# Merging the first table and constant transfers, issuing the first query weights from ScalarE, and fewer filler matmuls

**Profile.** One profiled execution on the slowest core, in us unless ns is written; L12 is line 12 of the kernel. 1 busy time (PEld: TensorE's weight loads), 2 busy tenths in 40 slices (PEclk: granted clock), 3 DMA queues, 4 the chain that ended last, 5 costly groups with the idle time before them and its releaser, 6 DMA issues.

```text
span 279.0 us, 7592 instructions; the slowest of 8 cores (276.7 to 279.0 us)
## 1 busy us (share of the span) xinstructions
PE 258.2 (93%) x2632; PEld 174.6 (63%) x2632; DVE 216.9 (78%) x561; ACT 193.8 (69%) x354; POOL 164.2 (59%) x182
## 2 busy tenths in 40 slices
PE   7599989999999999999999999999999999799696
PEld 6245666676666667567567576577576566467474
DVE  4279888897897897897897897897897797885633
ACT  6346748769786777777768768768768758567641
POOL 8357946448658558467467467467468565447000
PEclk9689999999999999999999999999999999999999
DMA  4960570741740641633623724703714802301400
GB/s 123 250 179 0 127 215 4 160 165 32 169 143 22 135 173 40 155 149 68 176 84 83 175 88 93 220 14 80 204 60 96 226 7 61 93 2 33 103 11 12
DMA packets 18327, 29.51 MB, mean 106 GB/s; under 512 B 3312, under 2 KB 5616, under 8 KB 18288
## 3 DMA queue, kind: packets, MB, share of 16 engines
q1 hardware_dynamic: 17856, 28.85, 38.8%
q10 hardware_dynamic: 432, 0.16, 0.2%
HBM read 17.07 MB, written 0.13 MB: 62 GB/s over the span
## 4 chain that ended last, share of the span: by engine, by line
PE 44%; DVE 21%; issue 14%; ACT 10%; POOL 5%; DMA 3%; SPq 1%; DVEq 1%; ACTq 0%; POOLq 0%
PE proj L1304 18%; PE turn L1290 9%; PE score L1351 5%; DVE on L925 4%; ACT sq L551 3%; DMA wqkv<-in_Wqkv_dram 3%; ACT L621 3%; PE turn L1490 2%; DVE rcos L866 2%; PE mix L1380 2%; POOL qkr L434 2%; DVE rsin L875 2%; PE stats L1424 2%; DVE den L910 2%; POOL rcos L427 2%
## 5 line engine op out<-in xcount | busy, mean ns | idle before, releaser
L1304 PE MATMUL proj<-wqkv,x_attn 128*128 128x512 f32 x144 | 78.9, 632 | 5.6 <-DMA wqkv<-in_Wqkv_dram 3.4
L427 POOL TENSOR_TENSOR rcos<-rcos,rsin 128x512 f32<-128x512 f32 x24 | 30.5, 1270 | 27.2 <-DVE rsin L875 23.4
L443 POOL TENSOR_TENSOR rsin<-q_raw,tables 128x512 f32<-128x512 f32 x24 | 30.5, 1272 | 22.7 <-ACT q_raw L558 22.7
L866 DVE TENSOR_TENSOR rcos<-proj,tables 128x512 f32<-128x512 f32 x48 | 32.9, 687 | 12.7 <-PE proj L1304 12.0
L551 ACT ACTIVATE sq<-proj 128x512 f32<-128x512 f32 x48 | 28.5, 598 | 15.9 <-DVE rsin L875 7.5
L450 POOL TENSOR_TENSOR rcos<-rcos,rsin 128x512 f32<-128x512 f32 x24 | 30.5, 1273 | 11.4 <-DVE root_h L836 9.7
L457 POOL TENSOR_TENSOR qkr<-rcos,rnorm 128x512 f32<-128x512 f32 x24 | 25.1, 1045 | 17.9 <-DVE rnorm L845 11.5
L581 ACT ACTIVATE k<-turn 64x512 f32<-64x512 f32 x48 | 28.3, 590 | 6.5 <-PE turn L1290 5.8
L1380 PEld LDWEIGHTS mix<-v,pT 128*32 128x32 f32 x768 | 19.8, 109 | 18.7 <-issue 9.6
L852 DVE TENSOR_REDUCE ssum<-sq 128x16 f32<-128x1024 f32 x24 | 29.2, 1218 | 2.5 <-issue 1.4
L1304 PEld LDWEIGHTS proj<-wqkv,x_attn 128*128 128x128 f32 x144 | 22.3, 193 | 13.9 <-issue 12.7
(11 more groups left out here) (116 smaller groups left out, 468.3 us busy)
## 6 DMA issues: line engine op xcount, KB each, us to landing
wqkv<-in_Wqkv_dram SPq DMA_DIRECT2D x36, 256.0 KB, 4.1
v<-vn SPq DMA_DIRECT2D x72, 128.0 KB, 2.4
wo<-in_Wo_dram SPq DMA_DIRECT2D x12, 256.0 KB, 4.4
v<-vn SPq DMA_DIRECT2D x36, 64.0 KB, 2.0
w<-in_W_dram SPq DMA_DIRECT2D x6, 342.0 KB, 4.8
w<-in_W_dram SPq DMA_DIRECT2D x6, 192.0 KB, 4.4
rotary<-in_rotary_dram SPq DMA_DIRECT2D x2, 96.0 KB, 7.6
wT<-in_wqkvT_dram SPq DMA_DIRECT2D x1, 192.0 KB, 6.2
```

The source lines that it names most:

```text
L427: nc.gpsimd.tensor_tensor(rcos[:, h, K], rcos[:, h, K], rsin[:, h, K], ALU.add).then_inc(k_added[h], 1)
L443: nc.gpsimd.tensor_tensor(halves(rsin[:, h, Q]), halves(q_raw[:, h])[:, :, ::-1, :], rotary_table(u, Q, 1), ALU.mult).then_inc(q_rotated_s ...
L866: nc.vector.tensor_tensor(halves(rcos[:, h, i]), halves(proj_bank[i][:, :]), rotary_table(u, i, 0), ALU.mult).then_inc(rotated_cos[i][h], 1)
L1304: nc.tensor.matmul(proj_bank[h if i == V else i][:, :], x_attn[:, tokens(u)], wqkv[:, layer(u) % 2, h, i], start=True, stop=True).then_inc ...
```

**Old kernel.**

- time, median of 3 (range): 280.43 us (279.73 to 280.8)
- the profiled execution's own time: 280.82 us
- its span, slowest core (all cores): 279.0 us (276.7 to 279.0)
- TensorE busy, matmuls: 258.2 us, 93%
- VectorE busy: 216.9 us, 78%
- ScalarE busy: 193.8 us, 69%
- GpSimd busy: 164.2 us, 59%
- SyncE's queue of transfers (q1): 17856 packets, 28.85 MB
- ScalarE's queue of transfers (q10): 432 packets, 0.16 MB

**Task.**

```python
def attn_layer(x, Wqkv, qs, ksc, Wo):
    q, k, v = split_heads(x @ Wqkv)
    q = l2norm(q) * qs
    k = l2norm(k) * ksc
    freqs, scale = rotary_tables(n)
    cos, sin = (jnp.cos(freqs), jnp.sin(freqs))
    q = q * cos * scale + rotate_half(q) * sin * scale
    k = k * cos / scale + rotate_half(k) * sin / scale
    return merge_heads(local_attention(q, k, v)) @ Wo

xn = _layernorm(x)
y = xn
for i in range(6):
    y = attn_layer(shift_tokens(y), Wqkv[i], q_scale[i], k_scale[i], Wo[i]) + y
    y = ffn_layer(shift_tokens(y), ln_g[i], ln_b[i], W1[i], b1[i], W2[i], b2[i]) + y
return x + block_attention(xn, Wq, bq, Wk, bk, Wv, bv) + y
```

**Change tried.** The scales of all layers now lie behind the rotary angles in one array in DRAM, already copied to every partition, so that angles and first scales of a kind (keys, queries) come in one transfer instead of two; the block mask and the value bias are one constant, `rows0`, with a semaphore of its own, instead of two. The first half's query weights and the query tables are issued from ScalarE's queue right behind the identity, ahead of ScalarE's first activation. SyncE's first loads are now x, K of half 0, key tables, K and Q of half 1, V of both. Five fillers of TensorE between its first projections are taken out: three of 512 columns and two of 256.

```diff
...
@@ -109,8 +118,7 @@
         w1 = sb("w1", [P, DEPTH, 2, NF, PART])
         w2 = sb("w2", [P, DEPTH, NF, DIM])
         vectors = sb("vectors", [P, VECTORS])
-        rotary = sb("rotary", [P, 2, TILES, 3 * DIM_HEAD // 2])
-        scales = sb("scales", [P, 2, DEPTH, DIM_HEAD])
+        rotary = sb("rotary", [P, 2, ANGLES + DEPTH * DIM_HEAD])
         tables = sb("tables", [P, DEPTH, 2 * COS_SIN, TILES, DIM_HEAD])
         ident = sb("ident", [P, P])
         ident16 = sb("ident16", [P, P], BF16)
@@ -120,9 +128,8 @@
         windows16 = sb("windows16", [P, TILES, CHEADS, 2 * WINDOW], BF16)
 
 
-        blocks = sb("blocks", [P, P])
+        rows0 = sb("rows0", [P, 2, P])
         wT = sb("wT", [P, 3, DIM])
-        bv = sb("bv", [P, DIM])
         xc0 = sb("xc0", [P, SEQ])
         sq0 = sb("sq0", [P, SEQ])
         veps0 = sb("veps0", [P, TILES])
...
@@ -330,23 +335,20 @@
                                  values.broadcast_to([WINDOW, n, HALF])).then_inc(done, 16)
 
             sp.dma_start(acc[:, :], x_d).then_inc(loaded_x, 16)
-            for h in range(2):
-                for i, v in enumerate((ks_d, qs_d)):
-                    sp.dma_start(wqkv[:, 0, h, i], wqkv_d[0, h][:, i]).then_inc(loaded_wqkv[0][i][h], 16)
-                    if h == 0:
-                        sp.dma_start(scales[:, i, 0:1], v[0:1].partition_broadcast(P)).then_inc(loaded_rotary[i], 16)
-                        sp.dma_start(rotary[:, i], rotary_d[:, i]).then_inc(loaded_rotary[i], 16)
+            for h, i in ((0, K), (1, K), (1, Q)):
+                sp.dma_start(wqkv[:, 0, h, i], wqkv_d[0, h][:, i]).then_inc(loaded_wqkv[0][i][h], 16)
+                if h == 0:
+                    sp.dma_start(rotary[:, i, 0:ANGLES + DIM_HEAD], rotary_d[:, i, 0:ANGLES + DIM_HEAD]).then_inc(loaded_rotary[i], 16)
             for h in range(2):
                 sp.dma_start(wqkv[:, 0, h, V], wqkv_d[0, h][:, V]).then_inc(loaded_wqkv[0][V][h], 16)
             sp.dma_start(wT[:, :, :], wqkvT_d).then_inc(loaded_first, 16)
-            sp.dma_start(blocks[:, :], blocks_d).then_inc(loaded_first, 16)
-            sp.dma_start(bv[:, :], bv_d.partition_broadcast(P)).then_inc(loaded_first, 16)
+            sp.dma_start(rows0[:, :, :], rows_d).then_inc(loaded_rows, 16)
             for h in range(2):
                 load_wo(0, h)
             load_w1(0)
             load_w2(0)
-            for i, v in enumerate((ks_d, qs_d)):
-                sp.dma_start(scales[:, i, 1:DEPTH], v[1:DEPTH].partition_broadcast(P)).then_inc(loaded_scales, 16)
+            for i in (K, Q):
+                sp.dma_start(rotary[:, i, ANGLES + DIM_HEAD:], rotary_d[:, i, ANGLES + DIM_HEAD:]).then_inc(loaded_scales, 16)
 
             for u in range(UNITS):
                 t, l = u % TILES, layer(u)
@@ -407,8 +409,9 @@
                 kind, first, n, at, scale = ((i * COS_SIN, 0, 2, 0, 0), (i * COS_SIN + 1, 0, 1, low, low),
                                              (i * COS_SIN + 1, low, 1, 2 * low, 0))[part]
                 out = tables[:, l, kind, :, first:first + n * low].rearrange("p t (a d) -> p t a d", a=n)
-                own = rotary[:, i, :, at:at + low].rearrange("p t (a d) -> p t a d", a=1)
-                by = scales[:, i, l:l + 1, scale:scale + n * low].rearrange("p o (a d) -> p o a d", a=n)
+                own = rotary[:, i, 0:ANGLES].rearrange("p (t a d) -> p t a d", t=TILES, a=3)[:, :, at // low:at // low + 1]
+                scale += ANGLES + l * DIM_HEAD
+                by = rotary[:, i, scale:scale + n * low].rearrange("p (o a d) -> p o a d", o=1, a=n)
                 nc.gpsimd.tensor_tensor(out, own.broadcast_to([P, TILES, n, low]), by.broadcast_to([P, TILES, n, low]),
                                         ALU.mult).then_inc(tables_ready[part][i], 1)
 
@@ -471,7 +474,7 @@
                 nc.gpsimd.tensor_tensor(rstd0[:, t:t + 1], veps0[:, t:t + 1], minus_half[:, 0:1],
                                         ALU.pow).then_inc(rstd0_ready, 1)
             for i in (K, Q):
-                pool.wait_ge(loaded_rotary[i], ROTARY)
+                pool.wait_ge(loaded_rotary[i], 16)
                 for part in (*COSINES, *SINES):
                     table(0, i, part)
 
@@ -631,6 +634,8 @@
 
 
             act.dma_start(ident[:, :], identity_d).then_inc(loaded_ident, 16)
+            act.dma_start(wqkv[:, 0, 0, Q], wqkv_d[0, 0][:, Q]).then_inc(loaded_wqkv[0][Q][0], 16)
+            act.dma_start(rotary[:, Q, 0:ANGLES + DIM_HEAD], rotary_d[:, Q, 0:ANGLES + DIM_HEAD]).then_inc(loaded_rotary[Q], 16)
             act.wait_ge(zeroed, 1)
             nc.scalar.activation(unused[:, 0:1], minus_half[:, 0:1], ACT.Exp).then_inc(tables_warm, 1)
 
@@ -1008,15 +1013,16 @@
 
             def first_values():
                 dve.wait_ge(v0_done, 1)
-                dve.wait_ge(loaded_first, FIRST)
+                dve.wait_ge(loaded_rows, 16)
                 nc.vector.tensor_tensor(v0, by_tile(stat_bank[:, 0:SEQ]),
-                                        bv[:, :].rearrange("p (o c) -> p o c", o=1).broadcast_to([P, TILES, DIM]),
+                                        rows0[:, 1:2].broadcast_to([P, TILES, DIM]),
                                         ALU.add).then_inc(v0_ready, 1)
 
             def first_below_peak():
                 dve.wait_ge(s0_done, 1)
+                dve.wait_ge(loaded_rows, 16)
                 nc.vector.tensor_tensor(s0, by_tile(mix_bank[:, 0:SEQ]),
-                                        blocks[:, :].rearrange("p (o c) -> p o c", o=1).broadcast_to([P, TILES, P]),
+                                        rows0[:, 0:1].broadcast_to([P, TILES, P]),
                                         ALU.add).then_inc(s0_masked, 1)
                 dve.wait_ge(s0_masked, 1)
                 nc.vector.tensor_reduce(peak0[:, :], s0, AX.X, ALU.max, negate=True).then_inc(peak0_done, 1)
@@ -1454,7 +1460,7 @@
 
             def first_project():
                 pe.wait_ge(xn0_ready, TILES)
-                pe.wait_ge(loaded_first, FIRST)
+                pe.wait_ge(loaded_first, 16)
                 for i in range(2):
                     last = nc.tensor.matmul(ffn_bank[:, i * SEQ:(i + 1) * SEQ], wT[:, i], xn0[:, :], start=True, stop=True)
                 last.then_inc(qk0_done, 1)
@@ -1512,20 +1518,16 @@
 
             project(0, 0, Q, (-1, 0, K))
             project(0, 0, K, (-1, 0, K))
-            keep_busy(2, HALF)
+            keep_busy(1, HALF)
             project(0, 1, K, (0, 0, K))
-            keep_busy(1, HALF)
             project(0, 1, Q, (0, 0, Q))
             first_project()
-            keep_busy(1, HALF)
             project(0, 0, V, (0, 1, K))
             first_score()
             mask(0, 0)
             project(1, 0, K, (0, 0, V))
-            keep_busy(1, 2 * P)
             turn_keys(0, 0, (-1, 0, K))
             project(0, 1, V, (0, 1, Q))
-            keep_busy(1, 2 * P)
             turn_queries(0, 0, (0, 0, K))
             project(1, 0, Q, (0, 1, V))
             turn_queries(0, 1, (0, 0, Q))
@@ -1695,15 +1697,15 @@
         f0, fs = f * PART, min(PART, MLP - f * PART)
         b1[:fs, :, :, f] = a["L0_ffn_b1"].reshape(DEPTH, 2, MLP)[:, :, f0:f0 + fs].transpose(2, 0, 1)
         w2[:fs, :, f] = a["L0_ffn_W2"][:, f0:f0 + fs].transpose(1, 0, 2)
+    scales = np.stack([a["L0_ffn_k_scale"], a["L0_ffn_q_scale"]]).reshape(2, DEPTH * DIM_HEAD)
     columns = {"ln_g": a["L0_ffn_ln_g"].T, "ln_b": a["L0_ffn_ln_b"].T, "b2": a["L0_ffn_b2"].T,
                "b1": b1.reshape(P, -1), "bqk": np.stack([a["L0_attn_bq"], a["L0_attn_bk"]], 1)}
     return {
         "wqkvT": np.stack([a[f"L0_attn_W{n}"].T for n in "qkv"], 1),
         "vectors": np.concatenate([columns[n] for n in VEC], 1),
-        "bv": a["L0_attn_bv"],
+        "rows": np.stack([first_mask().astype(f32), np.broadcast_to(a["L0_attn_bv"], (P, DIM))], 1),
         "Wqkv": wqkv,
-        "q_scale": a["L0_ffn_q_scale"],
-        "k_scale": a["L0_ffn_k_scale"],
+        "rotary": np.concatenate([rotary_angles().reshape(P, 2, ANGLES), np.broadcast_to(scales, (P, 2, DEPTH * DIM_HEAD))], 2),
         "Wo": a["L0_ffn_Wo"].reshape(DEPTH, 2, PAIRS, P, DIM).transpose(3, 0, 1, 2, 4),
         "W1": w1.reshape(P, DEPTH, 2, NF, PART),
         "W2": w2,
```

More of the change, by code:

```diff
@@ L30 @@
 NF = -(-MLP // P)
+ANGLES = TILES * 3 * DIM_HEAD // 2
 PART = -(-MLP // NF)
@@ L53, with rotary_angles @@
 VECTORS = sum(n for _, n in VEC.values())
-def shape_constants():
+def rotary_angles():
     f = np.float32
@@ L69, in shape_constants, with first_mask @@
     tables = np.stack([np.concatenate(t, -1) for t in ((ck, -sk, sk), (cq, -sq, sq))], 1)
-    rotary = tables.reshape(TILES, P, 2, 3 * DIM_HEAD // 2).transpose(1, 2, 0, 3)
+    return tables.reshape(TILES, P, 2, 3 * DIM_HEAD // 2).transpose(1, 2, 0, 3)
+def first_mask():
+    b = np.arange(P) // BLOCK
+    return np.where(b[:, None] == b[None, :], 0.0, MASKED)
+def shape_constants():
+    f = np.float32
     r, j = np.arange(P)[:, None], np.arange(2 * WINDOW)[None, :]
```

(13 more changed lines are left out.)

**Predicted.** The prediction took one late transfer, the first query weights, to set the order of the first 25 us. Earlier projections (-2.4 us) and full clock (-2.0) sum to -4.4; 0.9 given back leaves -3.5: 276.9 us, range 274.9 to 279.6.

**Effect.** The edit saved 0.58% of the run time.

| | before | after |
|---|---|---|
| time, median (range) | 280.54 us (279.73 to 280.8) | 278.76 us (278.51 to 278.91) |
| ratio, 95% interval | | 0.9942 (0.9923 to 0.9961) |
| the profiled execution's own time | 280.82 us | 278.51 us |
| span of the slowest core | 279.0 us (core 2) | 276.7 us (core 3) |
| spans of all cores | 276.7 to 279.0 us | 274.7 to 276.7 us |

The account below looks back on a forecast made before the run.

Parts of the forecast that it names:

- the first step: First 25 us: the query weights, landing 8.61 us after issue, go out second on ScalarE's queue, so their wait vanishes.
- the full clock: First two projections: if TensorE's gap is short enough, they take about 1.7 us instead of 3.75, another -2.0 us.
- ScalarE's two extra transfer issues: Ahead of ScalarE's own work: two issues of 0.41 us bring x_attn's first tile about 0.7 us later, near 8.6 us.
- the forecast 8.9: Start of the first projections: near 8.9 us instead of 11.35, worth -2.4 us.
- 0.9 us given back: VectorE's waits on later weights: transfers crowd at the engines' limit (0.98 busy), so 0.9 us of the gain is returned.
- the query weights being there before x_attn: Start of the projections: query weights, sent second on ScalarE's queue with fewer and larger transfers around, land before x_attn.
- the five removed fillers: Between the first projections: 3.4 us of fillers, paying little by themselves since VectorE's and GpSimd's chain sets that stretch.
- the feared way to a slower kernel: Without fillers TensorE gaps awaiting turned keys, its clock falls, ScalarE's delay adds: 282.3 us; chance of slower 0.08.

**Why the prediction was wrong in size.**

The direction was right, and so was the first step, that the wait for the query weights would go; the gain was 1.8 us (ratio 0.9942, which is 1.6 us) instead of 3.5.

**Main cause: TensorE didn't get its full rate back.** The prediction held that without the wait for the query weights the first two projections would run at the full clock, in 1.7 us instead of 3.75, and took 2.0 us for that. On the slowest core they took 3.76 us after the change. No wait stands ahead of them now, but TensorE was at the lower rate when they came: a float32 matmul of 128 columns took 0.77 us at 8.51 us, where it took 0.46 us at 6.77 us before the change. At the very start it had idled 1.85 us, from 3.82 to 5.67 us. With two more filler matmuls in that gap, and the first matmul behind it at the same 5.67 us, all eight cores did the projections in 1.98 or 1.99 us, and the kernel took 277.3 us (ratio to before 0.9881, interval 0.9856 to 0.9907, against 0.9942, 0.9923 to 0.9961). So the lower rate costs about 1.7 us, the size of what was missing. (In it are 0.46 us by which the projections start earlier on the slowest core, as the short matmuls ahead of them are faster too.) The Trainium skill, page TensorE: Matmul & The Clock Gate, section What's actually happening, says that the lower rate is the default and that activity releases it. These runs agree: 3.76 us on the slowest core without the two fillers, 1.99 us with them.

That the gap alone is the reason isn't shown, and some rows speak against it. With the gap shortened by an earlier `centring` (GpSimd's memset told to wait for it), one core had no idle there and still needed 3.78 us. On two cores of the kernel after (2 and 5) TensorE was at the full rate at 5.67 us, behind the gap (0.46 us for 128 columns), and lost it before 7.88 us (0.77 us). What brings and holds the rate at the start is more work for TensorE; how much of it, and where, is open.

**x_attn came 2.06 us later, not 0.7.** The prediction saw ScalarE's two extra transfer issues as the price and put x_attn's first tile near 8.6 us. That price was right but hidden: ScalarE's first square waited 0.94 us for TensorE. What set x_attn was VectorE's write of `centring` (the matrix that TensorE centres x with), which ran into GpSimd's memset of k2 (3.64 to 5.44 us) and took 1.38 us instead of 0.23 to 0.32. Three of eight cores were caught so before, all eight in the profile after; in two other kernels with the same transfers ahead of it, five and seven. The identity that it needs reached VectorE at 3.79 us in the mean of the cores, against 3.55 before and 3.71 with the query weights issued by SyncE again; the slowest core after had it at 4.14 us, but so had a core before (4.13). With one profile of each, what delayed it isn't shown. The hold put the tile at 9.97 us and the projections at 10.02, 1.1 us behind the forecast 8.9. With the memset told to wait for `centring` the projections started at 8.85 us and the kernel took 277.9 us (two times, no interval), 0.9 us less, or 1.4 us by the ratio to the kernel before on the same chip. ScalarE's first square came 0.7 us late then, as forecast. That 8.85 is so near 8.9 is in part luck: the tile came at 8.80, not 8.6, and the matmul 0.05 us behind it, not 0.3. With the memset waiting and one more filler the kernel took 276.8 us, 3.9 us less than before by the ratio. The Trainium skill, page SBUF — State Buffer, section Who interferes with whom, says that VectorE in a two-port mode, which a tensor_scalar can enter, and GpSimd lock each other out for a whole instruction. The rows fit it, though none shows the mode: every caught `centring` ended at 5.52 or 5.53 us whenever it started, between 3.39 and 4.28 us.

**How the misses add up.** On the slowest core the prediction had VectorE's first rotation at 15.14 - 4.4 = 10.74 us, and it came at 13.82, 3.1 us later. Of that 1.1 us is the later start and 2.0 us the lower rate. The two are tied, since the held `centring` made the gap in TensorE's work, but lifting the hold gave the start back and not the rate (3.78 us on three cores, the slowest among them). The total missed by less than its terms, 1.2 us in the spans and 1.7 in the median times, because two terms erred the other way: 1.0 us behind the first rotation that wasn't counted and 0.9 us given back that wasn't needed. That is luck.

**The weights' wait did vanish, but not by ScalarE's queue.** The prediction counted on the query weights being there before x_attn, and on all eight cores they were. With them issued by SyncE again, and all else of the change kept, the projections waited for no weights either, and the ratio was 0.9932 (0.9908 to 0.9955), no different from that with the queue move. What the change leaves to have done it is the merging of transfers, which wasn't tried by itself. The Trainium skill, page DMA: Bandwidth & Descriptors, section Issuing engines are not separate DMA queues, says that transfers run on the same 16 engines whoever starts them and that another issuer saves only the issue time. Here that was 0.95 us of issuing (1.17 instead of 2.12 us), and no time at the end.

**The fillers were underrated.** The prediction let the five removed fillers pay nothing and gave back 0.9 us for late weights. One filler of 0.86 us stood between the second key and the second query projection and was on the path. From VectorE's first rotation to the copy of those queries it was 5.00 us before and 4.14 after. With the fillers back the kernel took 279.7 us, 0.9 us more by the medians and 0.6 by the ratios. The cost of crowded transfers that the prediction gave back for didn't show in the profiled run; with two more fillers at the start, where all came earlier, the slowest core's ScalarE waited 2.38 us for the window masks.

**What did not happen.** TensorE's new gaps between 15 and 25 us, the feared way to a slower kernel, didn't lower its rate: a projection there still took 1.10 us, as before, and two in a row 1.96 us.

**What to carry to other kernels.**

When a late transfer goes from the head of a chain, follow the second operand back to its first instruction on every core and every engine; here it hung on a 0.3 us operation that only just slipped in ahead of another engine's memset. A clock gain is earned before the work that is to enjoy it: read from matmul durations when the full rate is reached, and whether it is kept, and don't book it because one idle is gone. And in a kernel timed by the slowest of eight cores count how many cores show a hold-up: on three of eight it cost nothing that shows, as removing it from the kernel before gave a ratio of 1.0009 (0.9983 to 1.0036).

**What was not expected of the hardware.**

- VectorE's tensor_scalar of 128x128 took 0.23 us alone and up to 2.13 us against GpSimd's memset, while VectorE's own memset of k2 ran from 1.24 to 3.00 us beside GpSimd's memset of v2 (1.04 to 3.70 us) and was done before it. Where `centring` started early and wasn't caught it ended at 3.78 or 3.79 us whatever its start (3.09, 3.20, 3.32, 3.51), just behind the end of the memset of v2 at 3.70. Which of the two engines goes first where one memset follows another isn't settled: a `centring` with its start at 3.39 us was caught after the change, one at 3.52 us in the run with the fillers back was not.
- The granted clock column read 1.00 on cores whose matmuls ran at half rate from the kernel's start (core 3: 3.76 us for two projections), and 0.50 on core 5 of the same run, for the same duration. Core 5 had been at the full rate before, core 3 not.
- A core's start doesn't fix its span: with the query weights on SyncE the cores' first rotations were spread over 3.8 us (9.85 to 13.62), their spans over 4.7 us (271.9 to 276.6), but in the kernel after two cores with starts at 13.21 and 13.27 us had spans of 274.7 and 276.4 us. What makes that difference of 1.7 us is open.
